# One loop over token groups and expert quads, with the expert tiles picked while the groups run

### Which function is being tuned?

```python
def gnn(x, adj, W, b):
    d = jnp.power(jnp.sum(adj, axis=-1), -0.5); d = jnp.where(jnp.isinf(d), 0.0, d)
    return jax.nn.relu((adj * d[:, :, None] * d[:, None, :]) @ (x @ W.T + b))

def ffn(x, W1, b1, Wg, bg, Wd, bd):          # x: 16384 tokens x 128
    H = jax.nn.gelu(x @ W1 + b1, approximate=False)          # 512 wide
    probs = jax.nn.softmax(H @ Wg + bg); assign = jnp.argmax(probs, axis=-1)   # 8 experts
    for e in range(8):
        out = out + jnp.where((assign == e)[:, None], probs[:, e:e + 1] * (H @ Wd[e] + bd[e]), 0.0)
    return out

x = x + gnn(layernorm(x), adj, gnn_W, gnn_b)
x = x + ffn(layernorm(x), W1, b1, Wg, bg, Wd, bd)
```

### What does the change do?

Both phases run in one loop. Step c now also handles quad c - 11 (LAG = 11), so quads 0 to 20 run in the steps that also have a group, and quads 21 to 33 behind them. The table of tiles at the end of the graph phase is gone: on every second step VectorE picks the 8 tiles of the next two quads (PICK = 2) from the experts that have full tiles waiting, in ten dependent pieces that stand between other VectorE work; the last two picks (quads 30 to 33) come when all groups are ranked, and take partly filled tiles too. The four 128-wide expert products of a quad share one PSUM bank (ps_y), where each had a bank before, and all four column registers are loaded ahead of them; the mix of a group shares ps_a with the adjacency transposes. Groups and quads share ps_x and the two banks of ps_h. Quads get their own hidden_q. The rows of a quad are loaded 3 steps ahead (5 before). The order on GpSimd is the store of a quad, then the group's powers and scatters.

```diff
+UNROLL = 6
+PICK = 2
+AHEAD = PICK * T
+LAG = 11
+FULL_QUADS = GROUPS - 2
...
+        FIRST, LOOP, LOOP_END, END = -1, LAG + 3, LAG + 3 + 2 * UNROLL, QUADS + LAG + 2
+            for c in range(FIRST, LOOP):
+                body(0, c)
+            with eng.Fori(0, (LOOP_END - LOOP) // UNROLL) as k:
+                for j in range(UNROLL):
+                    body(k, LOOP + j)
+            for c in range(LOOP_END, END):
+                body(0, c)
...
         def quad(k, c):
-            if isinstance(k, int) and not 0 <= c < QUADS:
+            if isinstance(k, int) and not 0 <= c - LAG < QUADS:
                 return None
-            return Step(UB, k, c)
+            return Step(UB, k, c - LAG)
...
# SyncE
+            def scattered_upto(q, g):
+                sp.wait_ge(picked, q.picks)
+                if q.slot % PICK:
+                    return
+                for n in range(PICK) if not (q.fixed and q.n == 0) else range(-2, PICK):
+                    h = g(n)
+                    if h:
+                        sp.wait_ge(scattered[h.slot], 16 * T * (h.nth + 1))
...
+                if isinstance(k, int) and c == GROUPS + 3:
+                    fill(sp, range(E))
+                if q := quad(k, c + 3):
+                    scattered_upto(q, lambda n: group(k, c + 3 - LAG + 2 + n))
+                    if q.fixed and q.n == FULL_QUADS:
+                        sp.wait_ge(fill_in, 16 * (1 + E))
+                    after(sp, res_ok, T * (q.n - UB + 1))
                     load_tiles(sp, q, range(T))
...
# GpSimd
             def body(k, c):
+                if q := quad(k, c - 2):
+                    store(q)
                 if g := group(k, c + 1):
                     powers1(g)
                 if g := group(k, c - 1):
                     powers2(g)
                 if g := group(k, c - 4):
                     scatter(g)
...
# TensorE
+            def experts(q):
+                if q.fixed and q.n == 0:
+                    pe.wait_ge(experts_in, 16 * HC)
+                pe.wait_ge(picked, q.picks)
+                cols = [expert_column(pe, q, t) for t in range(T)]
+                pe.wait_ge(bh_sb, HC * (q.n + 1))
+                after(pe, res_ok, T * q.n)
+                for t in range(T):
+                    for c in range(HC):
+                        last = pe.matmul(ps_y[:, t * D:(t + 1) * D], hidden_q[:, q.slot2, c, t * P:(t + 1) * P],
+                                         wd_sb[:, c, bass.ds(cols[t], D)], start=(c == 0), stop=(c == HC - 1))
+                last.then_inc(y_ps, 1)
...
                 if three:
                     logits(three)
+                if nextq:
+                    yhat_transposes(nextq, two)
+                if curq:
+                    hidden_b(curq, 0, two)
+                    hidden_b(curq, 1, two)
                 if two:
-                    hidden_chunk(two, 0)
-                    hidden_chunk(two, 1)
+                    hidden_chunk(two, 0, curq)
+                    hidden_chunk(two, 1, curq)
                 if cur:
                     linear(cur)
+                if prevq:
+                    experts(prevq)
                 if two:
-                    hidden_chunk(two, 2)
-                    hidden_chunk(two, 3)
+                    hidden_chunk(two, 2, curq)
+                    hidden_chunk(two, 3, curq)
+                if curq:
+                    hidden_b(curq, 2, two)
+                    hidden_b(curq, 3, two)
                 if three:
                     ranks(three)
...
# ScalarE
                 if cur:
                     mixed_copy(cur)
+                if curq:
+                    tanh(curq)
+                    for t in range(COPIED_BIASES):
+                        copy_bias(curq, t)
+                if nextq:
+                    yhat_copy(nextq)
+                if curq:
+                    gelu_b(curq, 0)
+                    gelu_b(curq, 1)
                 if two:
                     gelu(two, 0)
+                    gelu(two, 1)
+                if cur:
+                    relu(cur)
                 if nxt:
                     normalize1(nxt)
                 if two:
-                    gelu(two, 1)
-                if cur:
-                    relu(cur)
-                if two:
                     gelu(two, 2)
                     gelu(two, 3)
+                if curq:
+                    gelu_b(curq, 2)
+                    gelu_b(curq, 3)
...
# VectorE (the ten steps of pick hold 16 small operations on 4 partitions)
+            def body(k, c):
+                if twoq:
+                    results(twoq)
+                statistics(nxt, one, two, four, Step(UA, k, c + 1).n)
+                if far:
+                    degrees(far)
+                if nextq:
+                    low_part(nextq)
+                for t in range(T):
+                    pick_step_of(k, c, t)
+                    if farq:
+                        normalize_b(farq, t)
+                if curq:
+                    probability(curq, 0)
+                pick_step_of(k, c, 4)
+                if curq:
+                    probability(curq, 1)
+                pick_step_of(k, c, 5)
...
+                pick_step_of(k, c, 8)
+                for t in range(T):
+                    if curq:
+                        add_bias(curq, t)
+                    if t == 0:
+                        pick_step_of(k, c, 9)
...
+                choose_and_normalize(three, nxt, one)
```

More of the change, by code:

```diff
@@ L264, in moe_gnn_kernel, with run @@
         adj_view = adj.rearrange("(g t) p m -> g p t m", t=T)
[L267 to L273, removed]
-                body(0, c)
[L275 to L287, removed]
+        FIRST, LOOP, LOOP_END, END = -1, LAG + 3, LAG + 3 + 2 * UNROLL, QUADS + LAG + 2
+        assert LOOP_END + 3 <= GROUPS
+        def run(eng, body):
+            for c in range(FIRST, LOOP):
+                body(0, c)
+            with eng.Fori(0, (LOOP_END - LOOP) // UNROLL) as k:
+                for j in range(UNROLL):
+                    body(k, LOOP + j)
+            for c in range(LOOP_END, END):
                 body(0, c)
@@ L341, in body @@
                 if isinstance(k, int) and c == 1:
+                    sp.wait_ge(v1_setup, 2)
+                    sp.dma_start(table[E * REGION:E * REGION + P], filler[:]).then_inc(fill_in, 16)
+                if isinstance(k, int) and c == 2:
                     sp.dma_start(bd_all[:], bd.rearrange("(a e) c -> a (e c)", a=1).to_broadcast([P, E * D])
                                  ).then_inc(bd_in, 16)
[L344 to L368, removed]
+                if isinstance(k, int) and 3 <= c < 3 + HC:
+                    h = c - 3
+                    sp.dma_start(wd_sb[:, h].rearrange("p (e o) -> p e o", e=E),
+                                 wd[:, h * P:(h + 1) * P].rearrange("e p o -> p e o")).then_inc(experts_in, 16)
+                if isinstance(k, int) and c == GROUPS + 3:
[5 more added lines that the diff above has]
+                    after(sp, res_ok, T * (q.n - UB + 1))
                     load_tiles(sp, q, range(T))
-            phase_b(sp, body)
+            run(sp, body)
         @block.gpsimd
@@ L456, in body @@
             def body(k, c):
-                if q := quad(k, c - 1):
+                if q := quad(k, c - 2):
                     store(q)
-            phase_b(pool, body)
+                if g := group(k, c + 1):
+                    powers1(g)
+                if g := group(k, c - 1):
+                    powers2(g)
+                if g := group(k, c - 4):
+                    scatter(g)
+                if isinstance(k, int) and c == 0:
+                    pool.wait_ge(ffn_in, 16 * 4)
+                    pool.tensor_copy(wg_sb[:, :, 0:E], wg_in[:]).then_inc(const_pool, 1)
+            run(pool, body)
             for s in range(UB):
@@ L511, in hidden_chunk @@
                         pe.wait_ge(const_dve, 2)
-                after(pe, h_sb, HC * g.n + c - 1)
+                if between and c < 2:
+                    pe.wait_ge(bh_sb, HC * between.n + c + 1)
+                else:
+                    after(pe, h_sb, HC * g.n + c - 1)
                 w = slice(c * P, (c + 1) * P)
@@ L525, in gate @@
                 for c in range(HC):
-                    last = pe.matmul(ps_g[32 * c:32 * c + 32], wg_sb[:, c], hidden[:, 0, c], start=True, stop=True)
+                    last = pe.matmul(ps_g[32 * c:32 * c + 32], wg_sb[:, c], hidden[:, c], start=True, stop=True)
                 last.then_inc(g_ps, 1)
@@ L545, in ranks, with yhat_transposes, hidden_b @@
                 last.then_inc(rank_ok, 1)
+            def yhat_transposes(q, before):
+                pe.wait_ge(yhat_ok, q.n + 1)
+                if before:
+                    pe.wait_ge(x2lo_sb, before.n + 1)
+                else:
+                    after(pe, ylo_sb, q.n)
+                for t in range(T):
+                    last = pe.transpose(ps_x[:, t * P:(t + 1) * P], yhat[:, t], ident[:])
```

(165 more changed lines are left out.)

322 lines of the change are left out of this document (103 added, 219 removed).

### Where does the old version spend its time?

One profiled execution on the slowest core, in us unless ns is written; L12 is line 12 of the kernel. 1 busy time (PEld: TensorE's weight loads), 2 busy tenths in 40 slices (PEclk: granted clock), 3 DMA queues, 4 the chain that ended last, 5 costly groups with the idle time before them and its releaser, 6 DMA issues.

```text
span 545.3 us, 14737 instructions
## 1 busy us (share of the span) xinstructions
PE 486.9 (89%) x3329; PEld 397.0 (73%) x3330; DVE 431.5 (79%) x1996; ACT 329.7 (60%) x692; POOL 364.1 (67%) x417
## 2 busy tenths in 40 slices
PE   2799999999999999999850899999999999999992
PEld 1577676676667667667520799999999999999992
DVE  5889999999999999999741677777777777777762
ACT  1467877877787787787630555555555555555550
POOL 3336888888888888888772155466666666665664
PEclk9999999999999999999995899999999999999997
DMA  9923233333323423211114232222222222222110
GB/s 224 263 79 100 76 111 115 89 97 114 111 77 108 119 79 105 83 38 36 40 61 109 71 92 82 80 77 84 80 80 80 76 80 77 82 83 82 41 39 15
DMA packets 68978, 48.17 MB, mean 88 GB/s; under 512 B 9011, under 2 KB 64567, under 8 KB 68928
## 3 DMA queue, kind: packets, MB, share of 16 engines
q1 hardware_dynamic: 57824, 29.16, 20.5%
q0 software_dynamic: 8448, 17.52, 9.5%
q10 hardware_dynamic: 2656, 0.92, 0.7%
HBM read 29.42 MB, written 18.66 MB: 88 GB/s over the span
## 4 chain that ended last, share of the span: by engine, by line
PE 44%; POOL 32%; issue 16%; DVE 4%; DMA 2%; ACT 1%; POOLq 0%; ACTq 0%; SPq 0%; DVEq 0%
POOL table L422 19%; POOL pow_out L405 8%; PE ps_h L590 6%; PE ps_h L591 6%; PE ps_h L592 6%; PE ps_f L600 5%; PE ps_g L600 5%; PE ps_a L600 5%; PE ps_u L600 5%; PE ps_x L581 3%; POOL rows L410 3%; POOL rows L419 1%; DMA adj_in<-in_adj_dram 1%; DMA table<-rows,index 1%; POOL out_dram L450 1%
## 5 line engine op out<-in xcount | busy, mean ns | idle before, releaser
L450 POOL DMA_INDIRECT out_dram<-result,token x136 | 135.1, 993 | 78.5 <-DVE result L1044 50.8
L422 POOL DMA_INDIRECT table<-rows,index x128 | 129.8, 1014 | 35.5 <-issue 35.2
L736 ACT ACTIVATE hidden<-ps_h,b_col 128x512 f32<-128x512 f32 x136 | 93.3, 686 | 91.3 <-PE ps_h L592 91.1
L687 ACT ACTIVATE hidden<-ps_h,b_col 128x512 f32<-128x512 f32 x128 | 84.8, 695 | 34.0 <-PE ps_h L516 33.9
L405 POOL TENSOR_TENSOR pow_out<-pow_in,minus_half 128x8 f32<-128x8 f32 x32 | 53.5, 1671 | 30.7 <-DVE pow_in L870 30.2
L590 PE MATMUL ps_h<-yhat_hi,w_hi 128*128 128x512 f32 x136 | 65.3, 480 | 1.6 <-DVE yhat_lo L1006 1.5
L514 PE MATMUL ps_h<-x2hat_hi,w_hi 128*128 128x512 f32 x128 | 56.7, 443 | 7.0 <-DVE x2hat_lo L804 5.2
L486 PEld LDWEIGHTS ps_f<-adj_t,xhat 128*128 128x128 f32 x256 | 33.4, 204 | 33.0 <-issue 30.7
L591 PE MATMUL ps_h<-yhat_lo,w_hi 128*128 128x512 f32 x136 | 54.4, 400 | 0.0
L592 PE MATMUL ps_h<-yhat_hi,w_lo 128*128 128x512 f32 x136 | 53.9, 396 | 0.0
L515 PE MATMUL ps_h<-x2hat_lo,w_hi 128*128 128x512 f32 x128 | 50.8, 397 | 0.0
(11 more groups left out here) (134 smaller groups left out, 1167.3 us busy)
## 6 DMA issues: line engine op xcount, KB each, us to landing
rows_b<-table SPq DMA_DIRECT2D x132, 69.5 KB
x_in<-in_x_dram SPq DMA_DIRECT2D x32, 256.0 KB, 3.1
adj_in<-in_adj_dram SPq DMA_DIRECT2D x32, 256.0 KB, 3.7
out_dram<-result,token POOLq DMA_INDIRECT x136, 2.3
wd_sb<-in_L_ffn_Wd_dram SPq DMA_DIRECT2D x4, 512.0 KB, 7.9
table<-rows,index POOLq DMA_INDIRECT x128, 2.5
bd_all<-in_L_ffn_bd_dram SPq DMA_DIRECT2D x1, 512.0 KB, 5.8
table<-filler SPq DMA_DIRECT2D x5, 69.5 KB, 3.7
```

The lines of the kernel that those rows point to most:

```text
L422: pool.indirect_dma_start(table, bass.IndirectOffsetOnAxis(ap=index[:, g.slot, t:t + 1], axis=0), rows[:, g.slot, t], None).then_inc(scatt ...
L450: pool.indirect_dma_start(out_rows, bass.IndirectOffsetOnAxis(ap=token[:, q.slot, t:t + 1], axis=0), result[:, q.slot, t], None, bounds_ch ...
L687: act.activation(hidden[:, 0, c], ps_h[c % 2][:], ACT.Gelu, bias=b1_col[:, c:c + 1]).then_inc(h_sb, 1)
L736: act.activation(hidden[:, q.slot2, c], ps_h[c % 2][:], ACT.Gelu, bias=b1_col[:, c:c + 1]).then_inc(bh_sb, 1)
```

### What were the times without the change?

| | us |
|---|---|
| median of 3 launches (lowest to highest) | 549.18 (548.15 to 549.44) |
| profiled execution: its time | 547.01 |
| profiled execution: its span | 545.3 |
| busy in the span: PE, PEld, DVE, ACT, POOL | 486.9, 397.0, 431.5, 329.7, 364.1 |

### Faster or slower?

The kernel now needs 17.4% more time.

| | us |
|---|---|
| median of 4 launches (lowest to highest) | 643.22 (642.45 to 648.0) |
| kernel before, same chip | 548.88 (548.15 to 549.44) |
| ratio, 95% interval | 1.174 (1.168 to 1.180) |
| profiled execution: time, span | 642.45, 640.4 |

The account below looks back on a forecast made before the run. TensorE was taken to bound both phases. Terms: 95.5 us to step 10, 304.5 merged, 12 drained groups, 88 for 13 quads alone, about 14 tail, giving 514; plus 5 waits and some 4 launch, stated as 522 us, range 511 to 539.

Parts of the forecast that it names:

- I add 5 us for new waits: Whole span: four column registers loaded in a row and two dependency chains sharing ps_x and ps_h cost 5 us together.
- 7.7 + 6.8 = 14.5 us: Steps with both a group and a quad: group 7.7 us plus quad 6.8 us, 21 steps taking 304.5 us.
- Group steps up to step 10 at the old pace: Start of the span, before merging: 41.6 us plus 7 group steps of 7.7 us, ending at 95.5 us.
- The other side: Merged steps: VectorE's small waits don't hide, 16.5 us instead of 14.5, time 559 us; slower by over 0.3%: chance 0.07.
- What the change was to remove: Between the phases, 257.27 to about 301 us: of 44 us, 12 are TensorE work that stays, 32 can go.
- 514 + 5 + 4: Whole kernel: span terms 514 us, new waits 5, launch some 4 longer than the span; stated as 522 us.
- The 4 us from span to time: Launch: some 4 us longer than the span.
- VectorE's share of a group step: Merged step: VectorE needs 7.1 us for the group, within 13.6 us of the step's 14.5.
- GpSimd's: Merged step: GpSimd comes next after VectorE, with about 12 us.

### Why was the prediction wrong?

**The time and its side.** The forecast was 522 us, range 511 to 539; the kernel took 643.22 us against 548.88 before. Both the side and the size were wrong. The main cause is a row of four register loads ahead of each quad's expert products; the second is one VectorE operation that was moved ahead of work that others wait for. With both put right the kernel took 581.69 us. That is still 34.6 us more than the kernel before beside it (547.07 us), so over a third of the loss remains.

**The step that failed: "I add 5 us for new waits".** The forecast named the four column registers (the place of each tile's expert weights) that are loaded in a row ahead of a quad's expert products, and gave all new waits together 5 us. This term is the main cause of the measured outcome. With the loads spread between other products and nothing else changed, the kernel took 593.75 us, 49.5 us less. With the row of loads put into the kernel before and nothing else changed, it took 594.39 us, 46.5 us more than the 547.89 us beside it. In the trace four loads start 0.77 us apart; the products already issued to TensorE cover the first 1.7 us of the row, and TensorE stands 1.1 to 1.7 us in most merged steps (a step with both a group and a quad) and about 1.75 us in a quad alone: 52.3 us in all ahead of the expert products. The price could have been read ahead of time, from the page of the kernel before:

```profile
L1033 DVE SCALAR_TENSOR_TENSOR biased<-bd_all,prob,rows_b 128x128 f32<-128x128 f32 x68 | 23.9, 352 | 20.8 <-issue 19.4
```

VectorE stood 19.4 us on "issue" ahead of the 68 operations that follow a column load, 0.29 us each.

**Merged steps at "7.7 + 6.8 = 14.5 us".** They took 17.8, with a group and a quad in each. One part of it was a wrong count: from the first to the last rank product there are 27 steps, not 28, so a group step was 8.0 us and the sum 14.8, 6 us over 21 steps. The column loads are the second part: with them spread the step took 16.0 us. The third is VectorE's order. The change put the low part of a group, which waits for a copy of what TensorE transposed only in this step, ahead of the statistics. VectorE stood 64.8 us there, and the index, the powers and the next x2hat came later. Putting it back alone gave 623.62 us, 19.6 us less; on top of the spread loads it gave 12.1 us, 581.69 us. In merged steps it gained little, 17.8 to 17.2 us: TensorE's wait for the index, 16.1 us between 112 and 440 us, went, and a wait for ScalarE's Gelu, 15.8 us, took its place. The forecast didn't look at this move at all. A smaller part is the hardware loop: its 12 steps averaged 18.3 us and the six behind it 17.2, and one step at the turn of the loop took 22.1 us, 2.6 us of them time in which ScalarE waited for nothing that the profile shows. Why was not tried.

**Group steps up to step 10 at the old pace.** The forecast had 95.5 us there; it was 111.9. Without a pick these steps took 9.1 us, with the low part put back 7.7, and the end of step 10 came at 104.2 us: about half of the 16 us is that same move. With a pick (VectorE's choice of the next 8 tiles) a step of a group alone took about 1.5 us more. The forecast saw no cost before the merging starts. In merged steps behind the loop, steps with and without a pick took 17.1 to 17.2 us alike, so there the picks cost nothing that shows.

**The other side: "VectorE's waits between small dependent operations don't hide".** The forecast gave this 16.5 us for a merged step. Its mechanism is in part real: VectorE's late index and low part held TensorE. But the largest wait was the register loads, which are TensorE's own. With both repairs the merged step is still 15.9 us, 1.1 above the sum of the parts. TensorE is then busy 302.1 of 327 us and VectorE 269.8; TensorE's longest waits between 112 and 440 us are 10.3 us for ScalarE's Gelu of a quad and 5.2 us for VectorE's low part, which frees the shared bank ps_x. With TensorE's products spaced out so that ScalarE no longer stops them, the time rose to 587.74 us, and the wait for the low part to 26.2 us. So taking away ScalarE's part alone does not help, and what is left is argued, not shown: it lies in the orders of VectorE and ScalarE and in the banks that groups and quads share. No bank was given back alone, and the four results of a quad that now wait for one bank were not split.

**What the change was to remove did go.** With the same orders and no step that has both a group and a quad, the kernel took 697.32 us, about 50 us more than merged; some 34 us of that, by an estimate from its steps, is a lower clock in its quads. So merging by itself was not the loss. It also had less to gain than forecast: the forecast put TensorE's own work in the 44 us between the phases at 12 us, and the trace of the kernel before has TensorE busy 21.7 us from 257.3 to 301 us, so 22 us could go and not 32. The stretch between the phases disappeared, and the new stalls gave back more than it had held: up to step 10 14.6 us, in the merged steps 63.1, in the rest 17.3 net. In that rest, ten quads run with no group beside them: at 8.8 us where 6.8 were forecast they are 20 us; with the loads spread a quad alone took 7.5. At the end of the groups VectorE waited once for rows, 6.7 us in the kernel with both repairs, since the loads of the next quads stand behind the fillers in SyncE's order (the trace has the fillers from 477.6 to 485.9 us, the next loads from 486.8).

**Smaller slips in the sum.** Its terms, 514 + 5 + 4, make 523 us and not 522. The 4 us from span to time are about 2: the profiled execution of the kernel before has 547.01 us of time on 545.3 us of span. VectorE's share of a group step is 92.38 us in 98, 7.5 us of 8.0 and not 7.1. GpSimd's comes to 10.9 us for a group and a quad by the same rows, not 12. With the group step, the work between the phases and the launch put right and no new waits at all, the sum is about 534 us: a gain, and inside the stated range. So it is what the sum left out, the waits above all, that turned the side.

**The clock.** The forecast priced no lower clock outside the stretch between the phases. The changed kernel's page shows slices at 7 to 8 tenths along the whole span, and its four launches average 0.964 to 0.977, no better than the 0.976 of the kernel before, although the stretch between the phases, at 0.80, is gone. In the kernel without merging, with TensorE idle 1.9 us ahead of each quad's expert products, the quads alone ran at 0.88 on average, and 32 expert products took 5.46 us where they took 3.83 at full clock. The Trainium skill, TensorE: Matmul & The Clock Gate, section "A second HAM failure mode: psum-queue depth-cycling", tells of a kernel that cycles through PSUM banks and in which short idle times between groups of products make the clock swing between its two levels; by that rule a stall costs more than its own length, and this trace agrees, 1.6 us on a stall of 1.9. It doesn't follow every time: in the same kernel three quads in a row with idle times of 1.75 to 1.88 us kept 3.83 us, and with the row of loads in the kernel before, stalls of 0.8 to 1.4 us left the clock at 0.99.

### What carries over to other kernels?

In these runs a register load on the engine that sets the time was hidden while enough work was issued ahead of it, and stopped the engine beyond that: spread such loads, one between two pieces of work. When two pipelines are put into one loop, add up not only busy times but follow the ring from each engine's first wait back to itself through the program orders; an operation that waits for something made in the same step belongs behind all that doesn't need it. When a merge loses, run the new orders without the merge, and the suspect alone in the old kernel: here these two runs showed that the merge was not the loss and that the loads cost by themselves.

### What did the runs show of the hardware that was not expected?

- A column load (302 ns by itself) in a row of four takes a slot of about 0.77 us of TensorE's sequencer, since register and check instructions follow each. The same loads, spread, cost TensorE nothing in the traced merged step; in a quad alone, with two of them between the 32 expert products, these took 4.34 us instead of 3.83.
- In the kernel without merging the granted clock stood at its lower level (0.67 on average over the expert products) behind idle times of 1.83 to 1.89 us in steps of 10.5 us, and the mean over the quads was 0.88. Behind idle times of 1.75 to 1.88 us it also stayed full in some steps of 8.8 us. With idle times of at most 1.4 us in quad steps of 8.4 us the mean over the quads was 0.99.
- Taking one wait away often only moved it: 16.1 us that TensorE waited for VectorE became 15.8 us for ScalarE, and 10.3 us for ScalarE became 26.2 us for VectorE.
